# A graph-routed expert block: chunks 0 to 3 scaled by VectorE, two counts moved, the last chunk in halves

**Profile.** How to read it: one execution, slowest core, us unless ns; L and a number is a source line. 1 busy time by engine, 2 the same in 40 slices (tenths; PEclk the granted TensorE clock), 3 DMA queues, 4 the chain that set the end, 5 groups by cost and what they waited for, 6 DMA issues and landing times.

```text
span 382.5 us, 6697 instructions
## 1 busy us (share of the span) xinstructions
PE 349.0 (91%) x2074; PEld 234.0 (61%) x2074; DVE 317.9 (83%) x1353; ACT 229.2 (60%) x454; POOL 200.3 (52%) x207
## 2 busy tenths in 40 slices
PE   5889989999999999988999999999899928989955
PEld 3735455556565644544768765975767525579955
DVE  0399999999997999997991799899895939787794
ACT  3477858687878786734241275435736636999640
POOL 3132254554534230212787877777777777776021
PEclk9999999999999999997799999999999987999989
DMA  5950000000047000012011100110011100122003
GB/s 201 424 163 3 0 1 2 1 3 0 0 75 103 3 1 0 2 22 16 9 8 9 9 9 7 11 8 8 8 10 10 8 8 7 9 11 63 30 1 137
DMA packets 14523, 13.38 MB, mean 35 GB/s; under 512 B 8716, under 2 KB 12564, under 8 KB 14103
## 3 DMA queue, kind: packets, MB, share of 16 engines
q1 hardware_dynamic: 10390, 11.64, 10.8%
q0 software_dynamic: 4096, 1.32, 5.5%
HBM read 10.42 MB, written 2.52 MB: 34 GB/s over the span
## 4 chain that ended last, share of the span: by engine, by line
DVE 40%; POOL 35%; issue 12%; PE 6%; DMA 4%; ACT 1%; POOLq 0%; ACTq 0%; DVEq 0%; SPq 0%
POOL G L600 35%; DVE work L1201 7%; DVE work L1197 6%; DVE work L1139 6%; DVE work L1135 6%; DVE half_k L1135 2%; DVE work L1257 2%; PE bank L842 1%; DMA work<-cold_d 1%; DVE work L1390 1%; PE bank L650 1%; DVE work L1249 1%; PE bank L658 1%; PE bank L665 1%; DMA x_sb<-in_x 1%
## 5 line engine op out<-in xcount | busy, mean ns | idle before, releaser
L600 POOL DMA_INDIRECT G<-feat_d,slot_s x128 | 135.6, 1060 | 46.3 <-issue 38.7
L964 ACT ACTIVATE hid<-bank,b_sb 128x512 f32<-128x512 f32 x64 | 42.7, 692 | 67.1 <-PE bank L707 66.9
L707 PE MATMUL bank<-xc,w_sb 128*128 128x512 f32 (+1 forms) x128 | 65.0, 638 | 9.8 <-ACT hid L964 9.8
L719 PEld LDWEIGHTS bank<-w_sb,hid 128*128 128x128 f32 x512 | 62.3, 197 | 14.2 <-issue 10.6
L763 PE MATMUL bank<-work 128*128 128x512 f32 x128 | 66.4, 602 | 3.5 <-POOL work L541 1.9
L719 PE MATMUL bank<-w_sb,hid 128*128 128x128 f32 x512 | 64.4, 282 | 2.6 <-ACT hid L964 2.6
L928 ACT ACTIVATE work<-bank 128x512 f32<-128x512 f32 x64 | 38.3, 600 | 19.3 <-PE bank L755 18.4
L707 PEld LDWEIGHTS bank<-xc,w_sb 128*128 128x128 f32 x128 | 22.6, 201 | 33.2 <-ACT hid L964 20.5
L1358 DVE TENSOR_SCALAR work<-both_b 128x264 bf16<-128x264 bf16 x192 | 33.1, 348 | 11.6 <-PE bank L729 10.7
L933 ACT ACTIVATE work<-work 128x512 f32<-128x512 f32 x64 | 40.1, 628 | 0.0
L1364 DVE TENSOR_SCALAR work<-both_b 128x264 bf16<-128x264 bf16 x192 | 33.3, 350 | 0.8
(11 more groups left out here) (239 smaller groups left out, 582.0 us busy)
## 6 DMA issues: line engine op xcount, KB each, us to landing
work<-in_L_ffn_edge_index SPq DMA_DIRECT2D x2, 2048.0 KB, 14.4
x_sb<-in_x SPq DMA_DIRECT2D x4, 512.0 KB, 15.2
G<-feat_d,slot_s POOLq DMA_INDIRECT x128, 2.8
out<-x_sb SPq DMA_DIRECT2D x8, 256.0 KB, 2.2
work<-cold_d SPq DMA_DIRECT2D x8, 192.0 KB, 4.7
w_sb<-in_L_ffn_W SPq DMA_DIRECT2D x1, 512.0 KB
w_sb<-in_L_ffn_W SPq DMA_DIRECT2D x2, 256.0 KB
feat_d<-F SPq DMA_DIRECT2D x1, 280.0 KB, 6.4
```

The source lines that it names most:

```text
L600: pool.indirect_dma_start(out=G[:, g * S + i, :], out_offset=None, in_=feat_d[:, :], in_offset=bass.IndirectOffsetOnAxis(ap=slot_s[:, g, i ...
L707: mm(bank[f][:, :], w1_sb[:, e, f * P:(f + 1) * P], xc[:, bass.ds(j * CH, CH)], start=True, stop=True).then_inc(s_hid, 1)
L719: last = mm(bank[2 + q][:, (e - 1) * C:e * C], hid[:, (e - 1) % 2, f, q * P:(q + 1) * P], w2_sb[:, e - 1, f, :], start=False, stop=(e == E ...
L964: A(hid[:, e % 2, f, :], bank[f][:, :], ACT.Gelu, bias=b1_sb[:, e, f:f + 1]).then_inc(s_gelu, 1)
```

**Starting point.**

- median of three runs: 383.18 us
- profiled execution, its own time: 384.25 us
- its span: 382.5 us
- mean granted TensorE clock: 0.971 of full speed
- busy, share of the span: TensorE, VectorE, ScalarE, GpSimd: 91%, 83%, 60%, 52%

**Reference program.**

```python
x = x + conv_ref(ln_c(x), W, b)          # relu(cosine similarity)**2 times a 1x1 convolution, per image
t = to_tokens(x); z = ln_t(t)            # tokens x 128
# routing, per token: graph attention over the edges, then the two best of four experts
h = z @ W_gat;  e = leaky_relu(a_src[src] + a_dst[dst])
alpha = exp(e - e_max[dst]) / (denom[dst] + 1e-16)
agg = segment_sum(h[src] * alpha, dst) + b_gat
scores = layernorm(agg).reshape(M, HEADS, NUM_EXPERTS).mean(1)
topk_s, topk_i = top_k(scores, 2);  w = softmax(topk_s)
for ei in range(4):                      # dense experts, gated
    g = where(topk_i == ei, w, 0).sum(-1)
    out += g * (gelu(z @ W1[ei] + b1[ei]) @ W2[ei] + b2[ei])
return from_tokens(t + out)
```

**Change tried.** VectorE scales chunks 0 to 3 (it scaled 0 and 1), and ScalarE 4 and 5 (it scaled 2 to 5). Counts 1 and 2 stand earlier in TensorE's program. ScalarE's order of relayouts, exponentials and hidden layers is rearranged. For the last chunk VectorE also adds ScalarE's product into the sum, so that TensorE transposes two products and not three; the chunk is transposed, added and stored in two halves, each half in a bank of its own. Chunk 6 waits for ScalarE one tile at a time. There are 16 idle matmuls ahead of chunk 6 and not 12.

```diff
--- before.py
+++ after.py
@@ -84,8 +84,8 @@
 
 
 
-EARLY_V = range(2)
-EARLY = range(2, 6)
+EARLY_V = range(4)
+EARLY = range(4, 6)
 LATE = range(3 * GT // (CH // P), J)
 
 
@@ -496,11 +496,12 @@
                                 sp.dma_start(d_feat, feat_row_d[f:f + 1, i * HN:(i + 1) * HN].to_broadcast([P, HN])).then_inc(s_drow, 16)
 
             out_v = out.rearrange("b c h w -> c b (h w)")
-            for j in range(J):
+            for j in range(J + 1):
                 sp.wait_ge(s_o, j + 1)
-                b, n = divmod(j * CH, HW)
-                sp.dma_start(out_v[:, b, n:n + CH], x_sb[:, j * CH:(j + 1) * CH]).then_inc(s_st, 16)
-            sp.wait_ge(s_st, 16 * J)
+                at, width = (j * CH, CH) if j < J - 1 else ((J - 1) * CH + (j - J + 1) * CH // 2, CH // 2)
+                b, n = divmod(at, HW)
+                sp.dma_start(out_v[:, b, n:n + width], x_sb[:, at:at + width]).then_inc(s_st, 16)
+            sp.wait_ge(s_st, 16 * (J + 1))
 
         @block.gpsimd
         def _(pool):
@@ -805,11 +806,11 @@
             count_hot(0)
             experts(1, 3)
             experts(2)
-            experts(3, 0, 2)
             count_hot(1)
-            experts(3, 2)
-            experts(4)
+            experts(3)
+            experts(4, 0, 2)
             count_hot(2)
+            experts(4, 2)
             mm(hist_ps, zero_b[:, :], zero_b[:, :], start=False, stop=True).then_inc(s_hist, 1)
             pe.wait_ge(s_tnl, 1)
             pe.wait_ge(s_full, 1)
@@ -819,27 +820,34 @@
 
 
             for j in range(J):
-                n = EXPERTS - 1 if j in LATE else EXPERTS
+                parts = {LATE[0]: (0, 1, 2), LATE[1]: (1, 2)}.get(j, range(EXPERTS))
                 if j in LATE:
                     if j == LATE[0]:
 
                         pe.wait_ge(s_lastvar, 1)
-                        for _ in range(12):
+                        for _ in range(16):
                             mm(bank[MIX_BANKS[J - 1]][:, 0:P], ident[:, :], ident[:, :], start=True, stop=True)
                     pe.wait_ge(s_mixv, LATE.index(j) + 1)
                 if j in EARLY_V:
                     pe.wait_ge(s_mixve, j + 1)
                 elif j in EARLY:
                     pe.wait_ge(s_mixe, j - EARLY[0] + 1)
-                else:
-                    pe.wait_ge(s_mixa, j - LATE[0] + 1)
-                    if j > LATE[0]:
-                        pe.wait_ge(s_mixp, j - LATE[0])
+                elif j == LATE[1]:
+                    pe.wait_ge(s_mixp, 1)
                 if j == 2:
                     pe.wait_ge(s_Y, T)
                 for q in range(QT):
-                    for i in range(n):
-                        last = mm(bank[MIX_BANKS[j]][:, q * P:(q + 1) * P], acc[j % ACCS][:, i, q, :], ident[:, :], start=(i == 0), stop=(i == n - 1))
+                    if j == LATE[0]:
+                        pe.wait_ge(s_mixa, q + 1)
+                    to = MIX_BANKS[j]
+                    if j == J - 1 and q >= QT // 2:
+
+                        pe.wait_ge(s_o, 1)
+                        to = MIX_BANKS[0]
+                    for i in parts:
+                        last = mm(bank[to][:, q * P:(q + 1) * P], acc[j % ACCS][:, i, q, :], ident[:, :], start=(i == parts[0]), stop=(i == parts[-1]))
+                    if j == J - 1 and q == QT // 2 - 1:
+                        last.then_inc(s_tr, 1)
                 last.then_inc(s_tr, 1)
 
         @block.scalar
@@ -1036,7 +1044,7 @@
                     t = QT * j + q
                     for e in scaled_by(True, j):
                         last = A(acc[j % ACCS][:, e, q, :], Y[:, t, e * C:(e + 1) * C], ACT.Copy, scale=gate[:, t, e:e + 1])
-                last.then_inc(s_mixa, 1)
+                    last.then_inc(s_mixa, 1)
 
             act.wait_ge(s_small, SMALLS)
 
@@ -1049,18 +1057,18 @@
             hidden(2, 1, 2)
             relayout(0)
             hidden(2, 2, EXPERTS)
+            weights(0)
             hidden(3, 0, 1)
             outputs(2)
-            weights(0)
             hidden(3, 1, EXPERTS)
             hidden(4, 0, 1)
             outputs(3)
-            hidden(4, 1, 3)
+            hidden(4, 1, 2)
             relayout(1)
-            hidden(4, 3, EXPERTS)
+            weights(1)
+            hidden(4, 2, EXPERTS)
+            hidden(5, 0, 1)
             outputs(4)
-            weights(1)
-            hidden(5, 0, 3)
             act.wait_ge(s_flag, 1)
             full = act.value_load(flag[0:1, 0:1], min_val=0, max_val=1)
             with act.If(full):
@@ -1069,33 +1077,23 @@
                     A(d_z, d_z, ACT.Exp).then_inc(s_de, 1)
             own_exp()
             finish_exp(0)
-            hidden(5, 3, EXPERTS)
+            hidden(5, 1, EXPERTS)
+            finish_gate(0)
             hidden(6, 0, 1)
             outputs(5)
+            relayout(2)
             hidden(6, 1, 2)
-            finish_gate(0)
-            relayout(2)
-            hidden(6, 2, 3)
-            scale_early(2, 0)
             weights(2)
-            hidden(6, 3, EXPERTS)
+            hidden(6, 2, EXPERTS)
             hidden(7, 0, 1)
             outputs(6)
-            scale_early(2, 1)
-            hidden(7, 1, 2)
-            scale_early(2, 2)
             finish_exp(1)
-            hidden(7, 2, 3)
-            scale_early(2, 3)
+            hidden(7, 1, 3)
+            relayout_last(1)
             hidden(7, 3, EXPERTS)
-            scale_early(3, 0)
-            relayout_last(1)
+            finish_gate(1)
+            weights_last(1)
             outputs(7)
-            finish_gate(1)
-            scale_early(3, 1)
-            weights_last(1)
-            scale_early(3, 2)
-            scale_early(3, 3)
             scale_early(4, 0)
             scale_early(4, 1)
             scale_early(4, 2)
@@ -1627,7 +1625,14 @@
             def store(j):
                 dve.wait_ge(s_tr, j + 1)
                 n = slice(j * CH, (j + 1) * CH)
-                V.tensor_tensor(x_sb[:, n], x_sb[:, n], bank[MIX_BANKS[j]][:, :], ALU.add).then_inc(s_o, 1)
+                if j < J - 1:
+                    V.tensor_tensor(x_sb[:, n], x_sb[:, n], bank[MIX_BANKS[j]][:, :], ALU.add).then_inc(s_o, 1)
+                    return
+
+                for i in range(2):
+                    dve.wait_ge(s_tr, j + 1 + i)
+                    n = slice(j * CH + i * CH // 2, j * CH + (i + 1) * CH // 2)
+                    V.tensor_tensor(x_sb[:, n], x_sb[:, n], bank[MIX_BANKS[0 if i else j]][:, i * CH // 2:(i + 1) * CH // 2], ALU.add).then_inc(s_o, 1)
 
             def part_of(i):
 
@@ -1813,7 +1818,14 @@
                     step(V.tensor_tensor(acc[j % ACCS][:, e], Y[:, ts, e * C:(e + 1) * C],
                                          gate[:, ts, e:e + 1].to_broadcast([P, QT, C]), ALU.mult))
                 dve.wait_ge(s_d, done[0])
-                V.tensor_tensor(acc[j % ACCS][:, 2], acc[j % ACCS][:, 2], acc[j % ACCS][:, 3], ALU.add).then_inc(s_mixv, 1)
+                both = V.tensor_tensor(acc[j % ACCS][:, 2], acc[j % ACCS][:, 2], acc[j % ACCS][:, 3], ALU.add)
+                if j == LATE[0]:
+                    both.then_inc(s_mixv, 1)
+                else:
+
+                    chain(both)
+                    dve.wait_ge(s_mixa, 2 * QT)
+                    V.tensor_tensor(acc[j % ACCS][:, 2], acc[j % ACCS][:, 2], acc[j % ACCS][:, 0], ALU.add).then_inc(s_mixv, 1)
 
 
             dve.wait_ge(s_d, done[0])
@@ -1829,14 +1841,16 @@
             scores(0)
             ranks(0)
             gates(0)
+            scale_early(0)
+            scale_early(1)
             logits(2)
-            scale_early(0)
+            scale_early(2)
             sums(2)
             dve.wait_ge(s_d, done[0])
             with dve.If(full):
                 dense_results(1)
             shares(1)
-            scale_early(1)
+            scale_early(3)
             scores(1)
             ranks(1)
             logits_last(1)
```

**Outcome.** Slower: a run takes 1.4% more time than it did.

The changed kernel takes 389.18 us (median of four runs, 385.92 to 390.23) beside 382.6 us for the kernel before (four runs, 381.81 to 384.3): the ratio is 1.0137, 95% interval 1.009 to 1.0184. It is slower; 383.0 us had been predicted, in a range of 380.9 to 385.6.

What follows compares the result with a forecast made beforehand. The prediction took GpSimd's 128 gathers and what follows the last of them to set the end. It summed -1.0 us in the tail and +0.8 before it to -0.2 us: 383.0 us, range 380.9 to 385.6.

Steps and rivals of the forecast that it cites:

- GpSimd's gathers set the end, and nothing that they wait for changes: GpSimd's 128 indirect gathers, 35% of the chain: work moved before about 352 us buys nothing by itself.
- TensorE waits some 5 us for count 2's one-hots: At count 2, moved half a chunk sooner, TensorE waits some 5 us for one-hots that end at about 272 us.
- Most of it is absorbed by 7 us of idling later: TensorE idled about 7 us for a later relayout, which absorbs most of the some 5 us wait at count 2.
- The last group's first relayout waits for data, so mixing slips by 3 us, to 344: ScalarE's relayout, at 339.63 us, can't come sooner; the last expert's GELU slips about 3 us, mixing from 341.13 to about 344.
- Chunk 2's store uses up the slack of the last logits and may add 1 us: On VectorE, chunk 2 is mixed near 355 instead of 352; 2.50 us of slack is used up, perhaps adding about 1 us.
- The tail gains 1.0 us: After the gates, in chunks 6 and 7: VectorE's adds end 0.9 us sooner, a smaller store gives 0.1, together -1.0 us.
- The strongest way to the other side: TensorE restarts at lower clock, chunk 2 near 358, last logits 3 us or more late: 386 us; slower by over 1%: 0.12.

Runs made afterwards that it cites:

- the first four experiments: Changed kernel with counts moved back, kernel before with counts alone moved, changed kernel with close sooner, kernel before with changed tail; kernel before beside them: 383.62 us.

**Why the prediction was wrong.**

**The main cause.** The kernel became slower, 389.18 against 382.6 us, because TensorE reached the mixing of the finished chunks 8.4 us late (349.54 against 341.13 us), and chunk 2's add, which waits for that mixing, stands ahead of the last logits in VectorE's program. The lateness adds up as follows in the two traces.

- At the matmul that closes the histogram TensorE was 7.8 us late. It had waited 1.9 and 6.0 us for VectorE's one-hots of counts 1 and 2, and count 2 then took 10.06 us instead of 7.73; it had begun 1.4 us earlier than before and saved a wait of 1.1 us.
- That closing matmul had been left behind chunk 4's last experts. So VectorE's hot counts waited 5.7 us for it, the routing exponential came 4.8 us late, and TensorE idled 3.9 us for the hidden layer behind it instead of 0.7: 3.1 us more.
- Of the 7.2 us of idle time behind the third relayout 2.7 us stayed, so only 4.5 us were won back there, and 0.8 us at a small wait behind it.
- The rest, about 2.7 us, is the same matmuls taking longer after these waits; over 300 to 330 us the granted clock was 0.84, before it had been 0.89.

The second item was tested by itself. With the close put right behind count 2 the kernel took 385.9 us, 1.0067 of before (1.0029 to 1.0106), against 389.18 and 388.54 us for the whole change, 1.0137 and 1.0135 of before. Three traces in which the first count began equally early (199.25 to 199.29 us) show it best. Mixing began at 338.91 us in the old order, at 342.76 in the changed order with the close sooner, and at 345.33 with the close left behind (the changed kernel but for chunk 2's store, which comes after this point). So 2.6 of 6.4 us are the close. The other 3.9 us are put down by the traces to the waits for one-hots, the slower count 2, and ScalarE's and VectorE's new orders at the third relayout; no run took these away singly.

**GpSimd's gathers set the end, and nothing that they wait for changes.** The first half was true of the kernel before, and the second held: they ran from 178.6 to 352.5 us (before: 178.3 to 351.7). What failed is the use of it as a bound for the kernel after. Once TensorE was 8 us late, the chain left the gathers altogether.

**TensorE waits some 5 us for count 2's one-hots.** It waited 6.0 us. Named and sized nearly right, but without count 1's 1.9 us and the 2.3 us that count 2 lost to the clock. After the idle 6.0 us the granted clock was 0.50 over 270.5 to 274.5 us and back at 1.00 over 276.5 to 280.4, and the 132 instructions took 10.06 us; in four more traces with such a wait, of 5.3 to 12.5 us, they took 10.00 to 10.12. The Trainium skill ("TensorE: Matmul & The Clock Gate", section "What's actually happening") says the clock is set by how busy TensorE has recently been, with two levels, 1.2 and 2.4 GHz. These traces agree, with 0.50 behind the wait and 1.00 once the count had run for some us.

**Most of it is absorbed by 7 us of idling later. This is the step that failed.** TensorE was 7.8 us late before it came to that reserve, and 3.1 us more came on top through the hot counts. The reserve gave back only 4.5 of its 7.2 us. It was idle time before a hidden layer that stood behind the third relayout in ScalarE's old program, and the relayout waited there for a gather until 312.28 us. In the new program ScalarE came to that relayout at 316.63 us, with its data there, because TensorE had delivered the hidden layers before it late. Behind it ScalarE now takes the next exponential one hidden layer sooner. That exponential waited 2.0 us for VectorE's logits, and TensorE idled 2.7 us for the hidden layer behind it. In the trace of the changed kernel with chunk 2's store moved, which began early, that exponential waited 3.2 us and TensorE 3.9, and 1.3 us of it were VectorE's scaling of chunks 0 and 1, which now stands ahead of those logits. The prediction followed the counts along TensorE's program only, and did not ask who else waits for what stands behind them there: VectorE's whole routing chain hangs on the one line that closes the histogram.

**The last group's first relayout waits for data, so mixing slips by 3 us, to 344.** The relayout's row of before, at 339.63 us, shows no wait for data; ScalarE came to it straight from a scaling. In the changed kernel it ran at 343.26 us, 3.6 us later than before, and again not on the landing of data: ScalarE was still at hidden layers, which TensorE had delivered late. Only in the trace with the close put sooner, which had begun 4.6 us earlier, did the relayout wait for data, 0.7 us, and it ran at 337.26 us. Mixing began at 349.54, 5.5 us beyond the forecast.

**Chunk 2's store uses up the slack of the last logits and may add 1 us.** Right place, wrong size. The store began at 360.47 us instead of the forecast 355, and the logits at 361.07 instead of 355.24, 5.8 us later, which is the whole growth of the span. With that one store moved behind the last sums, the logits began 0.1 us after the relayout, 2.5 us sooner than by the spacing of the changed kernel. Its four runs took 381.66 to 388.19 us, median 385.8, against 388.54, too scattered to settle the size. The slip comes through a second door as well: in the changed kernel the last relayout itself was late (357.90 us against 354.49), with no wait for data, since ScalarE had chunk 7's outputs to copy and 20 products to scale first. The last gather had been issued at 352.51 us; before, the relayout began 2.8 us behind that issue. The Trainium skill ("PSUM — Partial Sum Buffer", section "Engine vs sequencer instructions") calls the queues of ScalarE, VectorE and GpSimd strict FIFO. This trace agrees: the relayout could have begun near 355.3 us by that spacing and ran 2.6 us later, behind the work ahead of it.

**The tail gains 1.0 us.** Right where the clock holds. With the tail changed alone, the last add ended 8.0 us behind the gates and not 8.9, and the kernel took 382.32 us, a ratio of 0.9985 (0.9951 to 1.0018). In the first trace of the whole change the granted clock fell to 0.54 in chunk 6, the 40 instructions took 6.36 us instead of 4.91, and the tail took 8.9 us again; in its second trace it held.

**The strongest way to the other side** had been TensorE restarting at the lower clock before the last expert, chunk 2 mixed near 358 and a time of 386 us. The place was right, chunk 2's store ahead of the last logits. The clock fell elsewhere, at count 2, and the hot counts were missing, hence 360.5 and 389 us.

**What the reordering is, seen whole.** With the counts alone moved the kernel took 398.02 us. With all of the change but the counts moved back it took 398.21. In the first, ScalarE's exponential stood behind a hidden layer that count 1 now held up, VectorE waited 9.5 us for it, TensorE 12.5 us for VectorE's one-hots, and VectorE then 14.0 us for the second relayout. In the second, ScalarE waited 8.2 us at an exponential for VectorE, which had itself waited 8.1 us for count 1, and TensorE stood 10.5 us. The counts and ScalarE's order are one arrangement, and neither can be judged as a part.

**What to carry to other kernels.**

When an instruction is moved in one engine's program, list every semaphore that is raised between its old and its new place, and everything raised behind it, and follow each waiter on the other engines. Here a closing matmul of 0.2 us that stayed where it was, with work moved in ahead of it, cost 2.6 us. Idle time later in the same engine's program is a reserve only once, and only if no other engine has to arrive there first. Where three engines hand work around in fixed orders, change the orders together: the halves of such a change, tried singly, can each lose more than twice what the whole one does.

**What the runs showed of the hardware.**

Behind the same 3.84 us of idle matmuls at full clock and the same idle 1.9 us, the granted clock fell to 0.53 or 0.54 in the next mixing in two traces (6.36 us for 40 instructions: the changed kernel, and the one with the counts moved back) and held in three (4.90 to 4.91 us: the changed kernel again, with the close sooner, and the tail alone). What decides between the two wasn't found.

The new order passes early lateness on. In two traces of the changed kernel and two of variants that are the same up to count 2, the first count (count 0) began at 203.82, 201.78 and 199.25 us, and count 2 at 270.54, 268.45 and 265.92, always 66.7 us later. In the old order it began at 205.22 and 199.29, and count 2 at 273.88 and 274.01: six microseconds were taken up on the way. The clock just before went with it; over 176 to 200 us it was 0.79 in the trace with the latest count 0 and 1.00 in those with the earliest. The changed kernel's eleven runs spread over 385.5 to 390.7 us, 5.1 us, and the nineteen of the kernel before on the chip of the first four experiments over 4.0 us. That the early clock makes this spread is likely from the traces, and wasn't tested.
